# Ternary feed-forward weights prepared in 96 blocks inside the attention tiles, codes kept in DRAM, and a new unit order within a tile

### Which function is being tuned?

```python
# x: [8, 4096, 1024]; per batch element
x = layernorm(x + attn(x))      # gated delta rule: qkv, conv, silu, z, beta, g, scan over tokens, W_out
x = layernorm(x + ffn(x))
def weight_quant(w):
    scale = 1.0 / clip(mean(abs(w)), 1e-05)
    return clip(round(w * scale), -1.0, 1.0) / scale
# act_quant: 127 levels by the row's largest value
ffn(x) = bitlinear(silu(bitlinear(x, w_gate)) * bitlinear(x, w_up), w_down)   # bitlinear quantises both sides
# w_gate, w_up: [4096, 1024]; w_down: [1024, 4096], all float32
```

### What was edited?

The separate weight stage goes. Each of 96 blocks of 128 x 1024 is loaded, summed by absolute value on ScalarE (five to a slot from slot -2), and later loaded again, scaled and rounded on ScalarE, clipped on GpSimd, transposed on TensorE and clipped to fp8 on VectorE (four to a slot from slot 6), and stored to DRAM. Each load is issued by SyncE one position ahead of its use, into one of two buffers. The codes come back in three transfers, two in slot 30 and one at the start of phase 2. Within a slot, OUT moves behind KU and NT, the second z unit ahead of the third convolution, and ScalarE's x1 normalisation (`a_ln`) to the slot's end. Several buffers are shared or dropped to make room.

```diff
     def unit_order(t):
+        tw = [[("TW", n, 0) for n in tern_blocks(t, q, 2)] for q in range(4)]
...
+    def tern_blocks(t, q, lag):
+        n = (t - NT0) * 4 + q - lag
+        return [n] if 0 <= n < 96 else []
...
+    def sync_wabs(e, t, i):
+        for n in abs_blocks(t, i, -1):
+            if n >= 2:
+                e.wait_ge(s_wab, n - 1)
+            e.dma_start(out=wsa[n % 2][:], in_=w_rows(n)).then_inc(s_wla[n % 2], 16)
+
+    def sync_wtern(e, t, q):
+        for n in tern_blocks(t, q, -1):
+            if n >= 2:
+                e.wait_ge(s_wtp, n - 1)
+            e.dma_start(out=wsb[n % 2][:], in_=w_rows(n)).then_inc(s_wlb[n % 2], 16)
+        for n in tern_blocks(t, q, 3):
+            wait_emptied(e, ("TW", n, 0))
+            e.dma_start(out=w8_rows(n), in_=w8o[n % 2][:].rearrange("p (i o) -> p i o", i=8)).then_inc(s_w8s[n % 2], 16)
...
     def sync_slot(e, t):
...
+        sync_wabs(e, t, 0)
+        sync_wtern(e, t, 0)
+        sync_wabs(e, t, 1)
         p = t - 1
         if has_tile(p):
             e.wait_ge(s_hn, p + 1)
...
             for ic in range(8):
                 e.dma_start(out=hnfm[:, ic * 128:(ic + 1) * 128], in_=hn[:, ic * 128:(ic + 1) * 128],
                             transpose=True).then_inc(s_hnf, 16)
+        sync_wtern(e, t, 1)
+        sync_wabs(e, t, 2)
+        p = t - 2
+        if has_tile(p):
+            e.wait_ge(s_x1v, p + 1)
+            e.dma_start(out=x1_d[p * 128:(p + 1) * 128, :],
+                        in_=x1t[:, (p % 2) * 1024:(p % 2 + 1) * 1024]).then_inc(s_x1s[p % 2], 16)
+        sync_wtern(e, t, 2)
+        sync_wabs(e, t, 3)
...
+        sync_wtern(e, t, 3)
+        sync_wabs(e, t, 4)
...
+    def a_wround(e, t, q):
+        for n in tern_blocks(t, q, 0):
+            m = n // 32
+            e.wait_ge(s_wlb[n % 2], 16 * (n // 2 + 1))
+            e.wait_ge(s_wsc, m + 1)
+            e.activation(out=wsb[n % 2][:], in_=wsb[n % 2][:], func=AF.Identity, scale=srep[:, 4 + m:5 + m],
+                         bias=mgc[:, 0:1]).then_inc(s_wrd, 1)
...
     def s_slot(e, t):
...
         a_qkv(e, t, 2)
+        a_wround(e, t, 1)
         a_round(e, t, 5, 0)
         a_conv(e, t, 1)
+        a_abs(e, t, 2)
         a_round(e, t, 5, 1)
         a_ba(e, t)
-        a_conv(e, t, 2)
+        a_wround(e, t, 2)
         a_z(e, t + 3, 1)
         a_P(e, t)
+        a_conv(e, t, 2)
         a_qkv(e, t, 3)
         a_NT(e, t + 1)
+        a_abs(e, t, 3)
+        a_ln(e, t - 2)
+        a_wround(e, t, 3)
+        a_abs(e, t, 4)
         a_st(e, t)
```

More of the change, by code:

```diff
@@ L42, in build_nc @@
     x1_d = nc.dram_tensor("x1s", [seq_len, D], F32, kind="Internal").ap()
+    w8_d = nc.dram_tensor("w8s", [128, 3 * 8 * INNER], F8, kind="Internal").ap()
     es = ExitStack()
@@ L118, in build_nc @@
     s_x1s = [sem("x1_stored0"), sem("x1_stored1")]
[L120 to L129, removed]
+    s_wla = [sem("abs_ld0"), sem("abs_ld1")]
+    s_wab = sem("abs_sum")
+    s_wrs = sem("abs_rowsum")
+    s_wsc = sem("w_scale")
+    s_wlb = [sem("tern_ld0"), sem("tern_ld1")]
+    s_wrd = sem("w_rounded")
+    s_wtp = sem("w_clipped")
+    s_w8s = [sem("codes_stored0"), sem("codes_stored1")]
+    s_w8l = [sem("gate_codes"), sem("up_codes"), sem("down_codes")]
     s_x1 = [sem("x1_ld0"), sem("x1_ld1"), sem("x1_ld2")]
@@ L153, in build_nc @@
     identB = sbt("identB", [128, 128], BF16)
+    srep = sbt("srep", [128, 8], F32)
+    mgc = sbt("mgc", [128, 1], F32)
+    mhalf = sbt("mhalf", [128, 1], F32)
     Fp = pst("Fp", [128, 3072], F32)
@@ L173, in build_nc @@
     wzT = sA("wzT", [128, 8 * D], BF16)
+    diag = sA("diag", [128, 64 * 128], BF16)
     woutT = sA("woutT", [128, 8 * D], BF16)
     wbaT = sA("wbaT", [128, 8 * 32], BF16)
-    diag = sA("diag", [128, 64 * 128], BF16)
     convw_sb = sA("convw_sb", [128, 64], F32)
@@ L182, in build_nc @@
     negh = sA("negh", [128, NH], F32)
-    Umat = sA("Umat", [128, 128], F32)
     TI = sA("TI", [128, 128], F32)
@@ L208, in build_nc @@
     gtri = sA("gtri", [128, 1024], F32)
+    Umat = gtri[:, 0:128]
+    sqs = gtri
     btri = sA("btri", [128, 1024], BF16)
@@ L234, in build_nc @@
     lnv1 = sA("lnv1", [128, 10], F32)
+    ones = sA("ones", [128, 128], F32)
+    sgs = sA("sgs", [128, 100], F32)
+    wsa = [sA("wsa%d" % i, [128, 1024], F32) for i in range(2)]
+    wsb = [sA("wsb%d" % i, [128, 1024], F32) for i in range(2)]
+    tern = [sA("tern%d" % i, [128, 1024], BF16) for i in range(2)]
+    w8o = [sA("w8o%d" % i, [128, 1024], F8) for i in range(2)]
     esA.close()
@@ L244, in build_nc @@
     wd8 = sB("wd8", [128, 32 * D], F8)
[L245 to L259, removed]
     x1g = [sB("x1g%d" % i, [128, 1024], F32) for i in range(3)]
@@ L293, in has_stexp, with abs_blocks, tot_at @@
         return t % 2 == 1 and 0 <= (t + 1) // 2 < NG
-    def unit_order(t):
-        seq = [("qkv", t, 0), ("E", t + 1, 0), ("E", t + 1, 1), ("conv", t, 0), ("kvk", t + 1, 0), ("qkv", t, 1),
-               ("ba", t, 0), ("z", t + 3, 0), ("qkv", t, 2), ("conv", t, 1), ("QK", t + 1, 0), ("QK", t + 1, 1),
-               ("conv", t, 2), ("z", t + 3, 1), ("qkv", t, 3), ("OUT", t - 1, 0), ("NT", t + 1, 0), ("OUT", t - 1, 1),
+    NA0 = -2
+    NT0 = 6
+    def abs_blocks(t, i, lag):
+        n = (t - NA0) * 5 + i - lag
+        return [n] if 0 <= n < 96 else []
+    def tern_blocks(t, q, lag):
+        n = (t - NT0) * 4 + q - lag
+        return [n] if 0 <= n < 96 else []
+    def tot_at(t):
+        return [m for m in range(3) if t == NA0 + (32 * m + 31) // 5 + 1]
+    def unit_order(t):
+        tw = [[("TW", n, 0) for n in tern_blocks(t, q, 2)] for q in range(4)]
+        seq = [("qkv", t, 0), ("E", t + 1, 0), ("E", t + 1, 1)] + [("tot", m, 0) for m in tot_at(t)] + [
+               ("conv", t, 0), ("kvk", t + 1, 0)] + tw[0] + [("qkv", t, 1),
+               ("ba", t, 0), ("z", t + 3, 0), ("qkv", t, 2), ("conv", t, 1)] + tw[1] + [
+               ("QK", t + 1, 0), ("QK", t + 1, 1), ("z", t + 3, 1), ("conv", t, 2)] + tw[2] + [
+               ("qkv", t, 3), ("NT", t + 1, 0)] + tw[3] + [("OUT", t - 1, 0), ("OUT", t - 1, 1),
                ("st", t, 0), ("conv", t, 3), ("kvv", t + 1, 0)]
-        ok = {"qkv": has_item, "conv": has_item, "ba": has_ba, "st": has_ba}
+        ok = {"qkv": has_item, "conv": has_item, "ba": has_ba, "st": has_ba,
+              "tot": lambda m: True, "TW": lambda n: True}
         return [u for u in seq if (ok[u[0]](u[1]) if u[0] in ok else has_tile(u[1]))]
@@ L376, in build_nc @@
     NYh = NY[:].rearrange("p (h c) -> p h c", h=16)
[L378 to L391, removed]
     def w1_rows(n):
@@ L431, in sync_setup, with w_rows, w8_rows @@
                         in_=convw_d[r * 128:(r + 1) * 128, :]).then_inc(s_cw, 16)
+    def w_rows(n):
+        m, r = divmod(n, 32)
+        if m < 2:
+            return (wg_d if m == 0 else wu_d)[r * 128:(r + 1) * 128, :]
+        return wd_d[(r // 4) * 128:(r // 4 + 1) * 128, (r % 4) * 1024:(r % 4 + 1) * 1024]
+    def w8_rows(n):
+        m, r = divmod(n, 32)
+        v = w8_d[:, m * 32768:(m + 1) * 32768]
+        if m < 2:
+            return v.rearrange("p (i o) -> p i o", i=8)[:, :, r * 128:(r + 1) * 128]
+        return v.rearrange("p (k o) -> p k o", k=32)[:, 8 * (r % 4):8 * (r % 4) + 8, (r // 4) * 128:(r // 4 + 1) * 128]
+    def sync_wabs(e, t, i):
[11 more added lines that the diff above has]
+            e.dma_start(out=w8_rows(n), in_=w8o[n % 2][:].rearrange("p (i o) -> p i o", i=8)).then_inc(s_w8s[n % 2], 16)
     def sync_slot(e, t):
@@ L459, in sync_slot @@
                             transpose=True).then_inc(s_hnf, 16)
+        sync_wtern(e, t, 1)
[7 more added lines that the diff above has]
+        sync_wabs(e, t, 3)
+        if has_tile(t):
+            if t >= 2:
+                e.wait_ge(s_x1s[t % 2], 16 * (t // 2))
+            e.dma_start(out=x1t[:, (t % 2) * 1024:(t % 2 + 1) * 1024],
+                        in_=x_d[t * 128:(t + 1) * 128, :]).then_inc(s_xr[t % 2], 16)
+        sync_wtern(e, t, 3)
+        sync_wabs(e, t, 4)
+        if t == NTT - 2:
+            wait_filled(e, ("conv", NTT - 4, 3))
+            for m in range(2):
+                for k in range(2):
+                    e.wait_ge(s_w8s[k], 256 * (m + 1))
+                e.dma_start(out=(wg8 if m == 0 else wu8)[:], in_=w8_d[:, m * 32768:(m + 1) * 32768]).then_inc(s_w8l[m], 16)
     def sync_phase1(e):
@@ L464, in sync_phase1 @@
             sync_slot(e, t)
[L466 to L477, removed]
     def sync_x1g(e, t):
@@ L484, in sync_ffn @@
     def sync_ffn(e):
-        e.wait_ge(s_twm, 96)
+        e.wait_ge(s_x1s[0], 16 * (NTT // 2))
+        e.wait_ge(s_x1s[1], 16 * (NTT // 2))
         for t in range(NTT + 2):
@@ L488, in sync_ffn @@
                 sync_x1g(e, 0)
+                for k in range(2):
+                    e.wait_ge(s_w8s[k], 768)
+                e.dma_start(out=wd8[:], in_=w8_d[:, 65536:98304]).then_inc(s_w8l[2], 16)
             if t + 1 < NTT:
@@ L509, in pool_setup @@
```

(167 more changed lines are left out.)

12 lines of the change are left out of this document (removed).

### Where does the old version spend its time?

How to read it: one execution, slowest core, us unless ns; L and a number is a source line. 1 busy time by engine, 2 the same in 40 slices (tenths; PEclk the granted TensorE clock), 3 DMA queues, 4 the chain that set the end, 5 groups by cost and what they waited for, 6 DMA issues and landing times.

```text
span 3261.2 us, 81240 instructions; the slowest of 8 cores (3222.1 to 3261.2 us)
## 1 busy us (share of the span) xinstructions
PE 2734.4 (84%) x31946; PEld 1633.6 (50%) x31946; DVE 1818.2 (56%) x2923; ACT 1402.0 (43%) x1762; POOL 751.2 (23%) x761
## 2 busy tenths in 40 slices
PE   4888898889889988640044799999999999999998
PEld 3666666666666666420044444444444444444443
DVE  2267777777777777740089545445454444544443
ACT  2555555555555555314545333333333333333322
POOL 3355555555555555520000000000000000000000
PEclk8999999999999999765556899999999999999988
DMA  8111111111111111108988000000000000000000
GB/s 125 30 39 48 48 48 48 48 48 48 47 48 48 48 44 35 34 29 290 339 306 301 27 27 20 23 24 27 27 27 27 27 20 20 27 26 27 26 14 20
DMA packets 131935, 206.72 MB, mean 63 GB/s; under 512 B 88528, under 2 KB 88528, under 8 KB 129520
## 3 DMA queue, kind: packets, MB, share of 16 engines
q1 hardware_dynamic: 122304, 184.68, 17.5%
q0 software_dynamic: 9264, 16.85, 3.6%
HBM read 167.95 MB, written 33.55 MB: 62 GB/s over the span
## 4 chain that ended last, share of the span: by engine, by line
PE 66%; DVE 10%; DMA 7%; SPq 7%; issue 4%; ACT 3%; POOL 2%; DVEq 0%; ACTq 0%; POOLq 0%
PE Fp L1062 14%; PE Fp L1044 14%; PE Fp L1051 14%; SPq L458 6%; PE Gp L702 4%; PE Gp L830 4%; DVE wtn L1320 3%; PE Fp L864 3%; PE Gp L717 3%; POOL rsm L616 2%; PE Gp L768 2%; DMA hnfm<-hn 2%; PE Gp L728 2%; PE Gp L1032 2%; DVE wlo L1315 2%
## 5 line engine op out<-in xcount | busy, mean ns | idle before, releaser
L1044 PE MATMUL Fp<-wg,xqfm 128*128 128x512 fp8e4 x2048 | 494.7, 385 | 1.3 <-ACT xqfm L1600 1.3
L1051 PE MATMUL Fp<-wu,xqfm 128*128 128x512 fp8e4 x2048 | 493.4, 385 | 0.0
L1062 PE MATMUL Fp<-wd,hqfm 128*128 128x512 fp8e4 x2048 | 456.5, 385 | 0.0
L1615 ACT ACTIVATE sil<-Fp,xsc 128x512 f32<-128x512 f32 x256 | 175.9, 687 | 580.3 <-PE Fp L1044 580.3
L671 POOL TENSOR_TENSOR lnv<-lnv,mhalf 128x1 f32<-128x1 f32 x32 | 17.6, 549 | 1766.5 <-DVE lnv L1390 1766.5
L1350 DVE SCALAR_TENSOR_TENSOR h<-Fp,xsc,sil 128x512 f32<-128x512 f32 x256 | 192.0, 750 | 389.8 <-PE Fp L1051 379.0
L1051 PEld LDWEIGHTS Fp<-wu,xqfm 128*128 128x128 bf16 x2048 | 202.6, 99 | 249.1 <-issue 30.6
L1062 PEld LDWEIGHTS Fp<-wd,hqfm 128*128 128x128 bf16 x2048 | 202.5, 99 | 248.5 <-issue 30.3
L1044 PEld LDWEIGHTS Fp<-wg,xqfm 128*128 128x128 bf16 x2048 | 196.2, 99 | 213.2 <-issue 28.4
L702 PE MATMUL Gp<-xfm,wqkvT 128*128 128x256 bf16 x2048 | 252.0, 277 | 22.3 <-ACT qkvs L1453 15.7
L702 PEld LDWEIGHTS Gp<-xfm,wqkvT 128*128 128x128 bf16 x2048 | 194.2, 99 | 54.6 <-issue 26.7
(11 more groups left out here) (209 smaller groups left out, 4482.2 us busy)
## 6 DMA issues: line engine op xcount, KB each, us to landing
wst<-wg SPq DMA_DIRECT2D x16, 2048.0 KB, 14.4
wst<-wu SPq DMA_DIRECT2D x16, 2048.0 KB, 12.6
wst<-wd SPq DMA_DIRECT2D x16, 2048.0 KB, 12.5
x1t<-x SPq DMA_DIRECT2D x32, 512.0 KB, 4.0
x1s<-x1t SPq DMA_DIRECT2D x32, 512.0 KB, 2.6
x1g<-x1s SPq DMA_DIRECT2D x32, 512.0 KB, 3.2
out<-ot SPq DMA_DIRECT2D x32, 512.0 KB, 2.6
xbst<-x POOLq DMA_DIRECT2D x32, 256.0 KB, 4.2
```

The lines of the kernel that those rows point to most:

```text
L1044: r = e.matmul(psg, lhsT=xqfm[:, xb + ic * 128: xb + (ic + 1) * 128], rhs=wg8[:, ic * INNER + cc * 512: ic * INNER + (cc + 1) * 512], star ...
L1051: r = e.matmul(psu, lhsT=xqfm[:, xb + ic * 128: xb + (ic + 1) * 128], rhs=wu8[:, ic * INNER + cc * 512: ic * INNER + (cc + 1) * 512], star ...
L1062: r = e.matmul(psolA if oc == 0 else psolB, lhsT=hqfm[:, kk * 128:(kk + 1) * 128], rhs=wd8[:, kk * 1024 + oc * 512: kk * 1024 + (oc + 1) * ...
L1615: e.activation(out=sil[:, (cc % 2) * 512:(cc % 2) * 512 + 512], in_=psg, func=AF.Silu, scale=xsc[:, 4 + 2 * (t % 2):5 + 2 * (t % 2)]).then ...
```

### How long did it take before?

| | us |
|---|---|
| time, median of 3 runs (lowest to highest) | 3241.77 (3239.86 to 3242.76) |
| profiled execution, its own time | 3262.76 |
| its span, slowest core | 3261.2 |
| busy PE / DVE / ACT / POOL | 2734.4 / 1818.2 / 1402.0 / 751.2 |
| last OUT of phase 1 to first gate matmul of phase 2, in the chain | from 1464.62 to 1822.46 |

### Did it help?

New time over old: 1.111, so slower.

The changed kernel took 3604.61 us, median of 4 runs (3602.78 to 3605.98), against 3241.79 us: a ratio of 1.111, 95% interval 1.108 to 1.114. It is 363 us slower than before, where 3130 us was forecast. The profiled execution of the kernel before took 21 us more than its median: on the core shown, the last 261 us, in phase 2, ran at a granted clock of 0.88, so the two profiles differ by 339 us and not by 363.

A forecast was written before the change was run, and what follows sets the result against it. The prediction took the order of waits behind SyncE's loads to set what the slots lose, more than busy work. 3242 - 340 + 228 (216 + 12) = 3130 us, 8 times in 10 between 3000 and 3215; faster 0.88.

The forecast's parts named there:

- Some 340 us leave the path.: Between phase 1's last output projection and the first gate matmul: removing the separate weight stage takes some 340 us off the path.
- The codes' reloads cost nothing.: Two large code reloads run under the last attention slots, the third under the first gate and up products: counted as nothing.
- The added busy work would cost perhaps 4 us a slot.: In the slots of 41.7 us, where every engine has idle time, added busy work alone would cost perhaps 4 us each.
- I estimate 9 us for each of the 24 slots that form codes.: In slots that form codes, waits for rounding loads cost 9 us each over 24 slots: 216 us.
- the one behind the hn transposes: Third rounding load of a slot, issued after eight hn transposes; ScalarE waits for it until about 32 us into the slot.
- 2 us in slots that only sum: The six slots that only take absolute sums grow by 2 us each, 12 us in all.
- The sentence on the other side: Load waits fall fully on the solve and GpSimd's clips delay decay and halo work: 15 us a slot, 360 us, 3262 us.

### Why was the prediction wrong?

The main cause: in the changed kernel SyncE issues every weight transfer from one list in program order, between waits that belong to other work, into rings of two buffers. Each late transfer holds ScalarE or VectorE in the middle of a slot, and the next transfer waits in turn for what they then do. With all transfers and all passes kept, moving the x1 store behind two weight transfers gave 220 us back (3604.61 to 3385.06 us). With the third rounding load ahead of the hn transposes and the code store ahead of the load at each position as well, the order of issue alone gave 354 us (3250.23 us). With the clips on VectorE added, the kernel took 3127.83 us, 477 us less than the change and 3.6% faster than before.

- *"Some 340 us leave the path."* Right. From the last `pow` on GpSimd (there is one in each slot) to the first gate matmul it is 38.6 us in the changed kernel and 373.3 us in the kernel before: 335 us less. A kernel with the new unit order and no weight work at all took 2899.39 us.
- *The codes' reloads cost nothing.* Right as far as it can be seen: 17 us from the last OUT to phase 2 hold the end of the last tile and the first quantising (some 10 us were forecast to stay), and in the first 51 us of phase 2 TensorE is busy 49.08 us, against 49.15 before.
- *The added busy work would cost perhaps 4 us a slot.* About right. With every pass kept but the reloads and the stores left out, slots that form codes took 47.4 and 45.4 us (with and without absolute sums) against 40.8: 6.6 and 4.6 us, 11 × 6.6 + 13 × 4.6 = 132 us in all.
- *"I estimate 9 us for each of the 24 slots that form codes."* This is the step that failed. Slots that form codes took 63.8 us, and 74.0 us where absolute sums are taken too: 23 and 33 us more. Over the eleven intervals with both and the thirteen with codes alone that is 11 × 33.2 + 13 × 23.0 = 664 us, where 216 were forecast. Less the 132 us of the passes, some 530 us come from the waits of reloads and stores and what follows from them. The three intervals with sums alone grew by 7.4 us each, not by 2.
- The sum closes on the two profiles: 335 us away, phase 1 from its first to its last `pow` 697 us longer (1952.9 against 1255.6 us), some 4 us at the start, and phase 2 some 28 us shorter, which is the lower clock at the end of the profile before (on core 6 of that execution phase 2 took 1410 us, as after the change: 1411): 339 us, the difference of the two spans. That profile was 21 us above the median of its kernel, so 363 us in the medians.

Why 9 us was too small:

1. The prediction followed one load, the one behind the hn transposes, and took the transposes to begin when hn is ready. They began when SyncE got that far: it first waited for a GpSimd clip, 3.63 us behind the `pow`, because the load before them needs that clip's buffer. In a slot from 1361 to 1424 us hn was ready at 1380.37 us, the transposes began at 1382.93, and the load behind them landed 37 us into the slot, where 32 were forecast. So this is some 5 us more than forecast.
2. It had no line for the code store. VectorE fills one of two code buffers and has to wait until the store of two blocks earlier has landed; one store of each slot stood behind the x1 store, itself released by ScalarE's normalisation late in the slot. VectorE stood 137 us for code stores in 800 us, 87 of them for this one, with U (the pass for which the state update waits) behind it. Issuing that store and the load beside it ahead of the x1 store took 220 us off by itself.
3. It took the waits as a list to be added up. They hide one another: with the third load moved ahead of the hn transposes as well, ScalarE's wait for loads fell from 158 to 89 us per 800 us and VectorE's for the store rose from 55 to 122, and the kernel took 3381.54 instead of 3385.06 us. Only with the store put ahead of the load did the time fall again, to 3250.23 us.
4. It let the loads of the absolute sums cost 2 us in slots that only sum, and nothing of their own beside the codes. They are issued from the same list, one of them behind the slot's last clip, and ScalarE stood 91 us for them in 800 us, with the solve's copies behind it. Slots with both kinds of block took 10.2 us more than those with codes alone in the changed kernel, 9.3 us more with the three moves in SyncE's list, but 2.6 us with the clips on VectorE and 2.0 us without reloads and stores.
5. It counted no lower clock. TensorE's granted clock was 0.98 in the slots of before and 0.79 between 590 and 1390 us after, with the engine busy 88% and 63% of the time. One of the two OUT groups of eight matmuls of a slot rose from 1.83 to 3.53 us. The clock came back as the gaps closed: 0.84 with the x1 store later, 0.89 with the store ahead of the load, 0.93 with the clips on VectorE, 0.98 without reloads and stores. So the waits cost twice. How much of the 530 us is clock wasn't separated; an estimate from two stretches of 800 us: a matmul kept TensorE busy 61 ns on average in the changed kernel (505.42 us for 8324) and 51 ns without reloads and stores (662.43 us for 13087), which at some 757 matmuls a slot is some 8 us, if all of it lies on the chain, of the 27 us by which their slots with both kinds of block differ.

The sentence on the other side named the right danger, load waits and clips, but with 15 us a slot; it was 23 to 33.

What GpSimd's clips are worth: they do matter, yet as a link and not as a load. Without reloads and stores GpSimd was busier (623 of 800 us against 398) in slots of 45 to 47 us. Moving the clips to VectorE gained 122 us, and ScalarE's waits for loads fell from 166 to 18 us in 800 us: each clip stood between a rounding and the load that needs its buffer. The move also took the slot's last clip out from behind a wait of GpSimd, and which of the two counted was not tried apart. What keeps that kernel at 48 to 51 us a slot, and not at 45 to 47, was not taken apart either.

### What carries over to other kernels?

When work is spread over a pipeline whose transfers one engine issues in order, write down for each transfer what the issuing engine waits for just ahead of it, and follow every buffer of a short ring all the way round: load, use, release, next load. Put transfers that are ready ahead of waits that are late, stores ahead of the loads beside them, and no slow pass between a buffer's last use and its reload. If taking one wait away changes nothing, look for the wait that grew by as much; and price a gap on TensorE with the clock it may lose.

### What did the runs show of the hardware that was not expected?

Issuing a DMA transpose held SyncE for 1.23 us at the median, 10 to 11 us for the eight of hn; a plain 512 KB load took it 0.35 to 0.38 us at the median. So the transposes are what it costs to stand behind.

GpSimd's clip (one input of 128x1024 float32, two operations, bf16 out) took 3.63 us each time, longer than its products of two tiles of this size (1.90 to 2.13 us). On VectorE the same clip:

```profile
L1301 DVE TENSOR_SCALAR tern<-wsb x96: 679/694/7992, 420.4 to 1595.2; 128x1024 bf16<-128x1024 f32 x96
```

Its median is 0.694 us and its longest 7.992 us (the columns are minimum, median and maximum in ns), with a mean of 1.549 us between 590 and 1390 us. All 35 clips that took more than 0.75 us ran while an instruction of GpSimd was under way (its DMA issues not counted), the longest through several of them in a row (1115.06 to 1123.05 us); of the 61 others one did. The Trainium skill, page "SBUF — State Buffer", section "Who interferes with whom", says that `tensor_scalar` on VectorE can take an SBUF port pair which it shares with GpSimd, and that whoever issues first blocks the other for the whole instruction; the trace agrees with that, though no run tried it apart. The Trainium skill, page "GPSIMD Engine Reference", section "4.1 Engine selection", calls one-input elementwise work on GpSimd roughly line-rate; here it took 5.2 times VectorE's median, and the measurement decides.
